# Reordered queues in a time-mix stage, and an output copy started behind two fetches

### What does this kernel compute?

```python
x = x + 0.5 * ffn(layernorm(x))
x = x + attn(layernorm(x))
x = x + 0.5 * ffn(layernorm(x))
# attn: five mixes of x with the token before it give r, k, v, the gate g and the decay w
r, k, v = xr @ Wr, xk @ Wk, xv @ Wv
g = tanh(xg @ gate_w1) @ gate_w2
wdec = exp(-exp(time_decay + tanh(xw @ decay_w1) @ decay_w2))
# per head, token by token:
y = r @ (S + u * outer(k, v));  S = wdec[:, None] * S + outer(k, v)
return (groupnorm(y) * ln_g + ln_b) * g @ Wo
# ffn: the router's top 2 experts per token, each with a limit of 1,280 tokens in order of arrival
out[token] = sum(gate * (gelu(x @ w1[e] + b1[e]) @ w2[e] + b2[e]))
```

### What was edited?

On VectorE, `gated(K)` stands before the last factors instead of behind `places(R)`, and `assign(Z)` is cut in two functions, the first of which stands before `factors(L, 2)`. On ScalarE `decays(F)` stands before `arrived(X)`. On TensorE `level(L, 2)` stands before `rate_and_gate(F, L, 0)`, and `inside(K)` before `turn_in(X)`. At the end, SyncE's copy of `acc` to the output also waits for the fetches of the first two pieces. No operation is added or taken away.

```diff
                 if END:
                     for m in range(UNITS):
                         sp.wait_ge(stored[m], (E - 1) * 32)
+                    for m in units(0):
+                        sp.wait_ge(fetched[m], 32)
...
-                def assign(g):
+                def slots_of(g):
...
                     c(dve.tensor_copy(row[w][:, :, TOKEN].bitcast(U32), S.token[:, tiles(g)]))
                     c.settle()
+
+                def shares_of(g):
+                    u, w = g % 2, g % RING
                     c(dve.tensor_tensor(gt[:, :, 1], gt[:, :, 0], ex[u][:, :], ALU.mult))
...
                     if live(K):
                         state(K)
+                    if live(Z):
+                        slots_of(Z)
                     factors(L, 2)
                     keep(L, 3)
                     if live(F):
                         clamp(F, 1)
                     if live(Z):
-                        assign(Z)
+                        shares_of(Z)
...
                     if live(K) and not live(L):
                         normal(K)
+                        gated(K)
...
                     factors(L, 5)
                     keep(L, 6)
+                    if live(K) and live(L):
+                        gated(K)
                     factors(L, 6)
                     if live(R) and live(L):
                         places(R)
-                    if live(K):
-                        gated(K)
...
                     if live(L):
                         gates(L, 1)
+                    if live(F):
+                        decays(F)
                     if live(X):
                         arrived(X)
-                    if live(F):
-                        decays(F)
...
-                    rate_and_gate(F, L, 0)
                     if live(L):
                         level(L, 2)
+                    rate_and_gate(F, L, 0)
...
                     rate_and_gate(F, L, 1)
+                    if live(K):
+                        inside(K)
                     if live(X):
                         turn_in(X)
-                    if live(K):
-                        inside(K)
```

### What did one profiled run look like?

How to read it: one execution, slowest core, us unless ns; L and a number is a source line. 1 busy time by engine, 2 the same in 40 slices (tenths; PEclk the granted TensorE clock), 3 DMA queues, 4 the chain that set the end, 5 groups by cost and what they waited for, 6 DMA issues and landing times. The chain is left out here.

```text
span 3022.1 us, 63559 instructions
## 1 busy us (share of the span) xinstructions
PE 2723.2 (90%) x21994; PEld 2170.5 (72%) x21994; DVE 1927.3 (64%) x4588; ACT 1649.1 (55%) x2813; POOL 1090.7 (36%) x1011
## 2 busy tenths in 40 slices
PE   6636999999999995899999999984999999999997
PEld 6625888888888883465656565653888888888886
DVE  5644666666666653578878888754666666666664
ACT  5514656656656652355555565542656656656663
POOL 2671322322322323334555556432232232232233
PEclk9999999999999997999999999996999999999998
DMA  9935544545544526301111111015445445445444
GB/s 338 316 117 119 89 82 90 89 81 89 89 80 89 90 37 186 143 16 44 34 54 37 52 37 51 33 44 116 81 86 95 79 87 94 81 85 94 82 67 150
DMA packets 541567, 281.23 MB, mean 93 GB/s; under 512 B 398487, under 2 KB 503707, under 8 KB 541056
## 3 DMA queue, kind: packets, MB, share of 16 engines
q1 hardware_dynamic: 479200, 202.41, 26.9%
q0 software_dynamic: 57888, 75.16, 14.5%
q10 hardware_dynamic: 4224, 0.52, 0.1%
HBM read 150.57 MB, written 146.41 MB: 98 GB/s over the span
## 5 line engine op out<-in xcount | busy, mean ns | idle before, releaser
L769 POOL DMA_INDIRECT acc_a<-ae_ob,ae_to x160 | 259.5, 1622 | 676.5 <-ACT ae_ob L718 568.9
L769 POOL DMA_INDIRECT acc_b<-be_ob,be_to x150 | 243.7, 1625 | 639.7 <-ACT be_ob L718 589.8
L736 ACT ACTIVATE be_h<-be_pH,b 128x512 f32<-128x512 f32 (+1 forms) x384 | 236.7, 616 | 363.9 <-PE be_pH L663 327.2
L736 ACT ACTIVATE ae_h<-ae_pH,b 128x512 f32<-128x512 f32 (+1 forms) x384 | 236.5, 616 | 346.4 <-PE ae_pH L663 327.8
L1471 POOL TENSOR_TENSOR m_xf<-m_tmp,m_xT 128x512 f32<-128x512 f32 x160 | 179.7, 1149 | 195.6 <-DVE m_tmp L1185 91.2
L1500 POOL DMA_INDIRECT slots_b<-m_row,m_sidx x128 | 135.6, 1060 | 213.4 <-issue 157.2
L1763 PEld LDWEIGHTS m_PP<-m_RP,m_KS 64*64 64x64 f32 x6656 | 120.4, 140 | 71.4 <-issue 70.6
L470 POOL DMA_INDIRECT slots_a<-ar_row,ar_sidx x128 | 125.9, 984 | 99.6 <-issue 73.2
L663 PE MATMUL ae_pH<-ae_xT0h,ae_w_0h 128*128 128x512 f32 (+1 forms) x256 | 88.3, 345 | 72.5 <-DVE ae_xT0l L845 71.4
L1763 PE MATMUL m_PP<-m_RP,m_KS 64*64 64x64 f32 x6656 | 135.5, 227 | 14.3 <-DVE m_A L1215 14.3
L1185 DVE SCALAR_TENSOR_TENSOR m_tmp<-m_B,m_ch,m_xx 128x512 f32<-128x512 f32 x160 | 113.9, 740 | 37.6 <-PE m_B L1873 27.6
(11 more groups left out here) (346 smaller groups left out, 8722.4 us busy)
## 6 DMA issues: line engine op xcount, KB each, us to landing
ae_stage<-in_w SPq DMA_DIRECT2D x64, 512.0 KB, 3.6
be_stage<-in_w SPq DMA_DIRECT2D x64, 512.0 KB, 3.5
slots_a<-empty SPq DMA_DIRECT2D x5, 4160.0 KB, 25.0
slots_b<-empty SPq DMA_DIRECT2D x5, 4160.0 KB, 31.3
ae_xq<-slots_a SPq DMA_DIRECT2D x252, 64.0 KB, 2.7
be_xq<-slots_b SPq DMA_DIRECT2D x252, 64.0 KB, 2.6
ar_xin<-in_x SPq DMA_DIRECT2D x16, 512.0 KB, 10.2
m_xin<-acc_a SPq DMA_DIRECT2D x16, 512.0 KB, 5.0
```

What stands on the lines that cost most here:

```text
L736: t = act.activation(dst[:, 0:SIZES[b]], pH[c % 2][:, 0:SIZES[b]], ACT.Gelu, bias=S.b1[:, bass.ds(i * (2 * FC) + (u * FC + f), 1)])
L769: pool.indirect_dma_start(S.acc[tag][:, :], bass.IndirectOffsetOnAxis(ap=to[m][:, q:q + 1], axis=0), ob[m][:, q, :], None, bounds_check=T ...
```

### How fast was the old version?

| what | before |
|---|---|
| median of 3 runs (lowest to highest) | 3028.73 us (3022.47 to 3029.22) |
| profiled execution: time, span | 3023.81 us, 3022.1 us |
| span: TensorE, VectorE, ScalarE, GpSimd busy | 90%, 64%, 55%, 36% |
| 1350 to 1850 us (mix): TensorE busy in each 100 us | 93.0 to 93.9 |
| the same: VectorE busy in each 100 us | 80.6 to 83.1 |
| the same: granted TensorE clock | 0.98, once 1.00 |
| one step, from one copy of the decays to the next (1399.79 to 1450.34) | 50.55 us |
| one level's 64 small products in that step, at most levels | 1.16 us |
| 2950 to 3022 us: TensorE busy, granted clock | 52.67 us of 72, 0.90 |
| 2940 to 3022 us: issue to landing, fetched sums / output rows | 19.8 us / 2.4 us (medians) |

### What was predicted before the run?

The prediction took TensorE to bound the mix, busy 93 to 94 of every 100 us. Its terms, 21 us of waits, 6 of clock and 11 at the end, summed to 38 us, so 2991 us, range 2974 to 3012.

### What happened to the run time?

Run time went down by 1.2%.

| | median of runs | ratio to before (95% interval) |
|---|---|---|
| before | 3025.73 us (4 runs) | |
| after | 2989.48 us (2981.80 to 2990.99, 4 runs) | 0.9875 (0.9853 to 0.9897) |

The changed kernel is faster by 37.8 us by the ratio (0.0125 of 3025.73; 31 to 44 by the interval); the medians differ by 36.3. The forecast of 2991 us came within 2 us in the sum, but not in its terms.

What follows compares the result with a forecast made beforehand.

Steps and rivals of the forecast that it cites:

- The gate product: VectorE, ahead of the last factors: fits into idle time, so TensorE's 5.9 us wait before the output product goes.
- Level two: TensorE, ahead of rate and gate products: starts some 0.6 us sooner; of 13.9 us in ten steps about 6 go.
- The clock's share: TensorE behind the first wait: a shorter gap spares part of the lower-clock stretches, some 6 us in all.
- The values' product: TensorE, ahead of the turn of the input: has its operands already and covers 3.3 us of wait in ten steps.
- The end: Two fetches ahead of the output copy land before their merge, against VectorE's 10.6 us wait: 11 us with clock's recovery.
- The way to a slower kernel: Slots and gate product delay the factors, levels wait longer, later copy holds last writes: about 3047 us; chance slower 0.04.

### Why the prediction held in the sum, and not in its terms

The main cause of the measured 37.8 us is the gate product's place in VectorE's queue. Before, VectorE made it behind the last level's decay factors and the routing's places, though its operands were there before, and TensorE stood waiting with the output product (7.3 us in eleven full steps, and 9.3 us before the last three products, of which 3.3 remain). At its new place the product started without a wait in each of the ten steps. Moved alone in the kernel before it gave 23.6 us (ratio 0.9922, 0.9906 to 0.9939); put back alone in the changed kernel it cost 22 us.

- **The gate product: right mechanism, too small.** The prediction counted TensorE's wait of 5.9 us before the output product in ten full steps, some 8 us in fourteen, and let the 1.2 us product lie in idle time of VectorE. The waits went, and the factors behind it were not delayed. What the step missed is that its wait was read only from full steps. Where the mix drains, the last three output products waited 2.72, 1.66 and 4.89 us for the gate product and then ran partly at the lower clock: 8.0 us between the two traces, 10.6 us between the changed kernel and the one with the product put back. The rest lies in the full steps, where the ten steps took 4.9 us longer with it put back and 10.2 us less with it moved alone (5.8 less than in a second trace of the old mix, where the clock fell less often), and in the steps around them.
- **Level two: about right in size, but most of the wait only changed its owner.** Level two ahead of the rate and gate products was to give 8 us of waits and 6 us of clock in fourteen steps. Its move alone gave 11.8 us (8 to 16). But level two now waits 0.60 or 0.83 us for VectorE's copy of level one, and TensorE's waits in 550 us fell by 4.3 us of 35.2, some 5 us in fourteen steps. The prediction reckoned the shorter wait right (0.6 us sooner), yet not that the time saved there would partly come back at the next bank, where the wait for the state update's release grew from 3.1 to 8.3 us. The clock did its part: it stayed at 1.00 all through the full steps. How much of the 11.8 us is the clock's stays open, as the next point says.
- **The clock's share was read from one execution.** Four of the ten full steps fell to the lower clock in the profile of the kernel before; in the trace with only the copy moved, whose mix is the same program, it was one of ten, and these ten steps took 490.3 us instead of 494.7, with nearly the same waits of TensorE. Either way a wait of about 1.35 us stood in front; most such waits were followed by no fall in the second trace. So the 6 us come from an execution with many falls. The Trainium skill ("TensorE: Matmul & The Clock Gate", Part 1: The HAM clock gate) says of the start of a kernel that the number of products at the lower clock differs from run to run. These two traces show the like in the middle of the mix, with 4.4 us between them.
- **The values' product: about right.** Put ahead of the turn of the input, it was to cover a wait of 3.3 us in ten steps, 4.6 in fourteen. Together with the moves of the decays on ScalarE and the slots on VectorE it gave 3.9 us (1 to 7).
- **The end: too large.** Starting the output copy behind two fetches was to give 11 us, with nothing taken off for the writes behind the copy. The copy moved alone gave 4.5 us (2 to 8), 7.8 by its trace. VectorE's 10.6 us of waiting for the fetched sums did go. The prediction said that the copy still ends before the last writes but may hold them up a little; in fact it held all ten. They began only when the copy had landed, 14 us behind the last fetch, and went out one by one: the last merge came 9.6 us sooner, the last write 8.0. The fetches took 19.8 us to land (median) before, 10.9 in the changed kernel and 4.6 in the run with the copy moved alone, whose first five landed in under 3 us, ahead of the copy. The Trainium skill ("DMA: Bandwidth & Descriptors", Queues, rings and completion order) states that each DMA engine takes its queues in turn, packet by packet; that fits fetches slowed by a copy of another queue, which is all that these traces show of it.
- **The way to a slower kernel did not come.** The prediction's rival was that the slots and the gate product delay the factors, and each level with them. VectorE's idle time before the factors fell from 49.2 to 26.3 us in 480 us, and TensorE's wait for level copies rose by 8.2 us; but that is in the main the wait that level two took over (0.60 or 0.83 us in each step), and the steps became shorter.

Each moved alone, the gate product gave some 15 us more than its 8, the end 6.5 us less than its 11 and level two 2 us less than its 14; all four parts together gave 6 us less than the sum of them alone, which their intervals allow. So the gate product, by the drain of the mix that was not counted and by more in the full steps than reckoned, made up for the end and for waits that came back. The sum of 38 us is right partly by that luck.

### What carries over to other kernels?

In an in-order queue, put the piece that another engine waits for ahead of those for which nobody waits yet; it is free where the queue would next wait itself, and the trace shows that as idle time before the next entry. Read the same wait also where a pipeline fills and drains: for the gate product the last three groups were worth 9.0 to 10.6 us here, the ten full steps 4.9 to 10.2 us. A wait that is taken away is only worth what the next wait leaves of it, so sum the waits of the bottleneck engine before and after, and take the clock's part from more than one execution.

### What was not expected of the hardware?

How often the lower clock came in the full steps differed from execution to execution; whether it came at all went with the program. Behind the same wait of 1.35 us the eight rate and gate products took 1.14 us in some of the ten steps of the kernel before and 1.30, 1.60, 1.87 or 2.08 us in others, and the steps with 1.12 us of wait never showed it. With level two behind those products, as before, the ten steps had 4, 2, 2, 1 and 1 falls of the clock in five traces (mean granted clock 0.986 to 0.997), each behind one of the waits of 1.32 to 1.35 us, of which each trace has five. With level two ahead of them, as in the changed kernel, the longest wait of TensorE there was 1.2 us, and three traces had no fall (1.00).
